# The zero-row check of a graph attention block: key sums as stationary operand, one piece per group

## The edit

The key sums, now masked into 32 columns per head group (head_mask is [P, 32], four columns of which are not zero), become the stationary operand, and 256 query columns the moving one. The four 256-column stretches of the 1024 queries go into four column tiles of the bank. One such piece per group, "z", comes behind both query halves; ScalarE copies its 128 x 256 result to SBUF (z_heads); a second new piece, "zt", turns it with two transposes of 128 x 128, and VectorE copies the four live columns of each tile to a_sum. In the schedule the pieces of a group take 4, 4, 4, 4, 1 and 1 units in the order k, k, q, q, z, zt, where they took 4, 4, 4, 1, 4, 1 in the order k, k, q, z, q, z.

```diff
--- before.py
+++ after.py
@@ -58,7 +58,7 @@
 VH = 2
 VW = D // VH
 TPV = 2
-KQZ = (("k", 0), ("k", 1), ("q", 0), ("z", 0), ("q", 1), ("z", 1))
+KQZ = (("k", 0), ("k", 1), ("q", 0), ("q", 1), ("z", 0), ("zt", 0))
 V = tuple(("v", i) for i in range(NT // TPV))
 BEFORE = KQZ + V[:2]
 LN = tuple(("ln", t) for t in range(NT))
@@ -82,8 +82,8 @@
 
 def schedule():
 
-    kqz = (4, 4, 4, 1, 4, 1)
-    pieces = pieces_of(0, V[2:], run(0, 2, 2)) + pieces_of(1, KQZ, run(7, 2, 3, 3, 1, 3, 1))
+    kqz = (4, 4, 4, 4, 1, 1)
+    pieces = pieces_of(0, V[2:], run(0, 2, 2)) + pieces_of(1, KQZ, run(7, 2, 3, 3, 3, 1, 1))
     for b in range(B):
         at = b * U
         pieces += pieces_of(b * G + 2, KQZ, run(at + 20, *kqz)) + pieces_of(b * VH + 1, V, run(at + 38, 3, 3, 3, 3))
@@ -214,10 +214,11 @@
         tree = sb("tree", [P, 512])
         leaf = sb("leaf", [P, 2, LEAF])
         adj_sum = sb("adj_sum", [P, NT])
-        head_mask = sb("head_mask", [P, HPG])
+        head_mask = sb("head_mask", [P, HD])
         k_sum = sb("k_sum", [P, 2, 2])
         k_total = sb("k_total", [P, 1])
-        k_heads = sb("k_heads", [P, 2, HPG])
+        k_heads = sb("k_heads", [P, 2, HD])
+        z_heads = sb("z_heads", [P, 2 * P])
         a_sum = sb("a_sum", [P, 2, NT, HPG])
         neg_max = sb("neg_max", [P, 2, PAIR])
         half_sum = sb("half_sum", [P, PAIR])
@@ -585,7 +586,7 @@
                 pool.wait_ge(s_evac, n + 1)
                 pool.tensor_tensor(k_total[:], k_sum[:, g % 2, 0:1], k_sum[:, g % 2, 1:2], ALU.add).then_inc(s_ktotal, 1)
                 pool.wait_ge(s_ktotal, g + 1)
-                pool.tensor_tensor(k_heads[:, g % 2, :], head_mask[:], k_total[:].to_broadcast([P, HPG]), ALU.mult
+                pool.tensor_tensor(k_heads[:, g % 2, :], head_mask[:], k_total[:].to_broadcast([P, HD]), ALU.mult
                                    ).then_inc(s_kheads, 1)
 
             def split(n, kind, g, i):
@@ -722,7 +723,7 @@
 
                 bank = bank_of(n)
                 if n < len(BEFORE):
-                    if kind in ("z", "v"):
+                    if kind in ("z", "zt", "v"):
                         pe.wait_ge(s_evac, n)
                     elif n >= 4:
                         pe.wait_ge(s_evac, n - 3)
@@ -757,11 +758,15 @@
                                        start=(k % len(steps) == 0), stop=(k % len(steps) == len(steps) - 1))
                 elif kind == "z":
 
-                    q_raw = raw[:, splits_before(NUMBER["q", g, i]) % RAWS, :]
                     pe.wait_ge(s_kheads, g + 1)
                     for j in range(NT // 2):
-                        mm = pe.matmul(bank[:, j * HPG:(j + 1) * HPG], q_raw[:, j * P:(j + 1) * P],
-                                       k_heads[:, g % 2, :], start=True, stop=True)
+                        q_raw = raw[:, splits_before(NUMBER["q", g, j // 2]) % RAWS, j % 2 * 2 * P:(j % 2 + 1) * 2 * P]
+                        mm = pe.matmul(bank[j * HD:(j + 1) * HD, 0:2 * P], k_heads[:, g % 2, :], q_raw, start=True, stop=True)
+                elif kind == "zt":
+
+                    pe.wait_ge(s_evac, n)
+                    for j in range(2):
+                        mm = pe.transpose(bank[:, j * P:(j + 1) * P], z_heads[:, j * P:(j + 1) * P], ident[:])
                 elif kind == "ln":
                     pe.wait_ge(s_xn, g * NT + i + 1)
                     for c in range(DC):
@@ -851,12 +856,15 @@
 
             def evacuate(n, kind, g, i):
 
-                if kind in ("out", "z"):
+                if kind in ("out", "zt"):
                     return
                 act.wait_ge(s_piece, n + 1)
                 if kind == "v":
                     act.copy(v_sb[:, g % VH, TPV * i:TPV * (i + 1), :], bank_of(n).rearrange("p (c n) -> p c n", n=VW)
                              ).then_inc(s_evac, 1)
+                    return
+                if kind == "z":
+                    act.copy(z_heads[:], bank_of(n)[:, 0:2 * P]).then_inc(s_evac, 1)
                     return
                 done = splits_before(n)
                 whole = raw[:, done % RAWS, :]
@@ -974,13 +982,12 @@
 
             def evacuate(n, kind, g, i):
 
-                if kind not in ("z", "out"):
+                if kind not in ("zt", "out"):
                     return
                 dve.wait_ge(s_piece, n + 1)
-                if kind == "z":
-                    rows = slice(i * NT // 2, (i + 1) * NT // 2)
-                    op = dve.tensor_copy(a_sum[:, g % 2, rows, :],
-                                         bank_of(n)[:, 0:PAIR * 2].rearrange("p (t h) -> p t h", h=HPG))
+                if kind == "zt":
+                    heads = bank_of(n)[:, 0:2 * P].rearrange("p (j t e) -> p t j e", j=2, e=HD)
+                    op = dve.tensor_copy(a_sum[:, g % 2].rearrange("p (t j) h -> p t j h", j=2), heads[:, :, :, 0:HPG])
                 elif g + 1 < B:
                     dve.wait_ge(s_xr[i % 2], 16 * (g * (NT // 2) + i // 2 + 1))
                     op = dve.tensor_tensor(x_res[:, i % 2, :], bank_of(n), x_res[:, i % 2, :], ALU.add)
```

## The program it belongs to

```python
q, k, v = (split_heads(h @ W.T) for W in (Wq, Wk, Wv))
a = jnp.einsum('bhnd,bhmd->bhnm', q, k) * scale + (adj + adj)[:, None]
row_nonzero = jnp.any(a != 0, axis=-1, keepdims=True)
a = jnp.where(row_nonzero, a, -jnp.inf)
p = jax.nn.softmax(a, axis=-1)
p = jnp.where(jnp.isnan(p), 0.0, p)
o = jnp.einsum('bhnm,bhmd->bhnd', p, v)
return x + o.transpose(0, 2, 1, 3).reshape(B, N, D) @ Wo.T
```

## Baseline

| quantity | value |
|---|---|
| median time | 2784.0 us |
| profiled execution: time, span | 2784.69 us, 2782.9 us |
| granted TensorE clock, mean | 0.997 of full speed |
| busy: TensorE, VectorE, ScalarE, GpSimd | 98%, 77%, 71%, 26% |
| chain that ended last: TensorE, VectorE, DMA, ScalarE | 88%, 8%, 2%, 1% |
| share of that chain: check's products (line 763) | 2% |
| scores of a unit (line 682) on that chain | 0.46 us |
| part of a projection (line 745, three matmuls) on that chain | 0.70 us |
| VectorE's copy of turned probabilities (line 928), mean | 687 ns |
| ScalarE's read of its accumulator (behind line 840), mean | 190 ns |

### Its profile

One profiled execution on the slowest core, in us unless ns is written; L12 is line 12 of the kernel. 1 busy time (PEld: TensorE's weight loads), 2 busy tenths in 40 slices (PEclk: granted clock), 3 DMA queues, 4 the chain that ended last, 5 costly groups with the idle time before them and its releaser, 6 DMA issues.

```text
span 2782.9 us, 60513 instructions
## 1 busy us (share of the span) xinstructions
PE 2729.9 (98%) x23360; PEld 2207.8 (79%) x23360; DVE 2153.7 (77%) x4173; ACT 1966.3 (71%) x3537; POOL 732.4 (26%) x1062
## 2 busy tenths in 40 slices
PE   6999999999999999999999999999999999999998
PEld 5787788877888788787788878887787877888776
DVE  4778878877787777777778877787777788787786
ACT  3777877777776777777767777777777777677674
POOL 3313324132231323323132221422224132241100
PEclk9999999999999999999999999999999999999999
DMA  5966566685576855768557785577755676665662
GB/s 175 292 203 185 139 173 199 184 244 171 160 200 200 245 149 167 219 187 237 160 162 202 213 235 159 154 203 229 206 163 167 202 221 201 168 188 153 195 183 70
DMA packets 270828, 526.14 MB, mean 189 GB/s; under 512 B 21456, under 2 KB 109520, under 8 KB 268496
## 3 DMA queue, kind: packets, MB, share of 16 engines
q1 hardware_dynamic: 270544, 522.28, 64.9%
HBM read 400.56 MB, written 121.63 MB: 188 GB/s over the span
## 4 chain that ended last, share of the span: by engine, by line
PE 88%; DVE 8%; DMA 2%; issue 1%; ACT 1%; SPq 0%; POOL 0%; POOLq 0%; DVEq 0%
PE ps L692 28%; PE ps L707 16%; PE ps L682 15%; PE ps L745 11%; PE ps L756 7%; PE ps L780 6%; DVE prob L918 4%; DVE probT L928 2%; PE ps L763 2%; PE ps L717 1%; DMA q_stack<-q_split 1%; PE ps L768 1%; DVE o_norm L996 1%; DMA k_stack<-k_split 0%; DVE x_res L986 0%
## 5 line engine op out<-in xcount | busy, mean ns | idle before, releaser
L918 DVE CUSTOM_DVE_ANT_0 prob<-ps,adj_sb 128x1024 f32<-128x1024 f32 x1024 | 1249.4, 1221 | 279.2 <-PE ps L682 268.9
L840 ACT ACTIVATE prob<-prob,neg_max 128x1024 f32<-128x1024 f32 x1024 | 1180.9, 1153 | 195.8 <-DVE neg_max L918 193.6
L692 PE MATMUL ps<-ident,prob 128*128 128x128 f32 x8192 | 1081.5, 274 | 16.9 <-DVE probT L928 8.9
L692 PEld LDWEIGHTS ps<-ident,prob 128*128 128x128 f32 x8192 | 944.7, 140 | 186.3 <-issue 34.7
L928 DVE COPY probT<-ps 128x512 f32<-128x512 f32 x1024 | 703.2, 687 | 301.7 <-PE ps L707 181.6
L849 ACT COPY probT<-ps 128x512 f32<-128x512 f32 x1024 | 599.0, 585 | 371.8 <-PE ps L692 274.8
L682 PE MATMUL ps<-k_stack,q_stack 128*128 128x512 f32 x2048 | 662.2, 404 | 15.4 <-DMA q_stack<-q_split 15.4
L707 PE MATMUL ps<-probT,v_sb 128*32 128x256 f32 x8192 | 468.6, 381 | 0.0
L745 PE MATMUL ps<-hT_hi,w_proj 128*128 128x512 f32 x1024 | 441.7, 435 | 0.0
L682 PEld LDWEIGHTS ps<-k_stack,q_stack 128*128 128x128 f32 x2048 | 356.7, 189 | 72.0 <-issue 15.1
L707 PEld LDWEIGHTS ps<-probT,v_sb 128*32 128x32 f32 x8192 | 253.1, 110 | 200.2 <-issue 46.3
(11 more groups left out here) (82 smaller groups left out, 1747.5 us busy)
## 6 DMA issues: line engine op xcount, KB each, us to landing
adj_sb<-in_adj SPq DMA_DIRECT2D x256, 512.0 KB, 4.4
q_stack<-q_split SPq DMA_DIRECT2D x256, 256.0 KB, 5.7
k_stack<-k_split SPq DMA_DIRECT2D x124, 512.0 KB, 8.1
k_split<-kf SPq DMA_DIRECT2D x64, 512.0 KB, 4.6
q_split<-qf SPq DMA_DIRECT2D x64, 512.0 KB, 5.7
w_proj<-w_split SPq DMA_DIRECT2D x62, 512.0 KB, 3.8
o_split<-o_hl SPq DMA_DIRECT2D x120, 256.0 KB, 6.2
x_ln<-in_x SPq DMA_DIRECT2D x116, 256.0 KB, 4.4
```

Source lines behind the costliest of these rows:

```text
L692: mm = pe.transpose(ps[:, 4 + half, c * P:(c + 1) * P], prob[:, u % DEEP, (4 * half + c) * P:(4 * half + c + 1) * P], ident[:])
L840: act.activation(prob[:, u % DEEP, :], prob[:, u % DEEP, :], ACT.Exp, bias=neg_max[:, n % 2, u % PAIR:u % PAIR + 1], scale=-1.0, accum_out ...
L918: dve.tensor_tensor_reduce(prob[:, u % DEEP, :], ps[:, 2 * (u % 2):2 * (u % 2) + 2, :].rearrange("p h m -> p (h m)"), adj_sb[:, tile % 2, ...
```

## Expected

TensorE was taken to set the pace, 2.03 us per plain unit, VectorE and ScalarE close behind. Of 1.0 us saved per group 0.5 is given back, so 0.5 us x 32 = 16 us gained: 2768 us, between 2755 and 2781.

## On the chip

New time over old: 0.995, so faster.

The changed kernel takes 2770.57 us (median of five runs, 2770.22 to 2771.19) against 2784.68 us for the kernel before, measured beside it. The ratio is 0.995 with an interval of 0.9937 to 0.9962: faster by 14.1 us, or 0.44 us for each of the 32 groups. The profiled execution has a span of 2768.4 us against 2782.9 before, at the same granted clock (0.997, so the 2.4 GHz level).

The account below looks back on a forecast made before the run.

Parts of the forecast that it names:

- 1.0 us per group saved on TensorE: Check on TensorE: old cost 1.8 us per group, replaced by new products and two transposes; 32 us in all 32 groups.
- 0.5 is given back: Two neighbouring check units behind the second query half: ScalarE's evacuation and new copy take back 0.5 us per group.
- the 0.55 of the forecast: New products on TensorE: eight instructions at the attention product's rate, about 0.45 us, with an edge 0.55.
- their 0.22: Two new transposes on TensorE: should cost as those of the reciprocals, 0.22 us.
- a slack that it did not name: ScalarE in the two check units: about 4.3 us needed even after using what slack there is.
- its 3.5 us for TensorE: The two check units on TensorE: 1.9 and 1.6 us long, 3.5 us together.
- 0.35 was estimated: ScalarE's new copy of the sums: less than 0.585 us for half the columns, estimated at 0.35 us.
- VectorE's pressure: VectorE's normalising in the two check units presses there too; no size given.
- The path to a slower kernel: ScalarE's whole 0.94 us of evacuations and the transposes' wait on the chain: 1.2 us per group against 1.0; slower 0.07.

## Looking back

### Why the prediction was right

The forecast was 2768 us, faster: 1.0 us per group saved on TensorE, of which 0.5 is given back because ScalarE is late behind the second query half, so 16 us gained. 2770.57 us was measured, 14.1 us gained. The direction and the mechanism hold, a saving on TensorE that arrives only in part. Both terms were too large by a fifth or more, and the second was put down to too few engines. That the sum came so close is in part luck: the saving was put about 6 us too high and what is given back about 4.5 us too high, and the two errors nearly cancelled.

**The main cause is the smaller price of the check on TensorE.** With the key sums as stationary operand in four column tiles, eight instructions take 0.57 us and two transposes 0.22 us per group, where the old products took two times 0.79. Keeping the old products and only moving them to the new place gave 2783.5 us against 2785.8 for the kernel before (ratio 0.9991, at most 0.19% faster), so the place brings about 2 us of the 14, at most 5. With the old products in the new place the chain stayed on TensorE through their two units, so the two evacuations by VectorE (0.165 us each) that became one (0.18 us) do not explain the gain either. The Trainium skill, in "TensorEngine Tiling (Array Packing)", section "Performance Considerations", lists a swap of stationary and streaming operand with fourfold column tiling for a right-hand side of 32 columns; here it had 4, and the trace agrees that the swap pays: 0.79 us for half of the queries became 0.57 for all of them.

**The saving on TensorE was taken as 1.0 us per group; it is about 0.8.** An old check costs 0.90 us in a unit that TensorE sets (0.79, and 0.11 that the scores behind it take longer), so 1.80 per group. This much was right. The new products cost 0.78, not the 0.55 of the forecast, which took eight of the 64 instructions of the product with V (0.45 of 3.59 us) and 0.1 for an edge. They take 0.57 for the instructions, 0.10 between the turn ahead and the first of them (in the order of time the turn starts at 483.31 us and takes 0.87 to the next instruction, the products start at 484.28), and again 0.11 in the scores behind. So the instructions themselves took more than their share of the long run, and there were two edges instead of one. The transposes cost their 0.22. So 1.80 - 1.00 = 0.80 us, or 26 us in 32 groups instead of 32.

**The time given back was taken as 0.5 us per group; it is 0.8 - 0.44 = about 0.36.** The forecast had no working for its 0.5. It added 2 x 1.93 + 0.585 + 0.35 = 4.8 us for ScalarE in the two units, came down to 4.3 for a slack that it did not name, and set 0.5 where 4.3 - 3.5 is 0.8; its 3.5 us for TensorE also left out the 0.22 us of the reciprocals' transposes, which stand in the first of the two units in half of the groups. Read directly, the second of the two units takes 1.98 us in the fourth group of a graph, where TensorE alone needs 0.87 + 0.22 + 0.46 = 1.55: 0.43 is given back. In the third group it is 1.86 - 1.55 = 0.31, and 0.18 in the unit behind; 0.11 was lost there with the old products in the same place too. That it is waits of TensorE, and not TensorE's own work, is shown twice. Leaving the whole check out of the changed kernel brought only 10.6 us (0.33 per group) although the check occupies TensorE for about 1.0 us per group; and doing the two transposes three times, 14 us more of TensorE in all, cost only 2.5 us, with the unit's length going from 1.98 to 1.99 us in the place where ScalarE is late.

**That ScalarE is what gives it back holds for three of the four groups of a graph.** In the second and the fourth group the two units are the third and fourth counted from a product with V, and the chain runs through ScalarE for 4.6 us on end; in the first they are the fifth and sixth, and it does so for 4.2 us. Its evacuation of the second query half (0.60 us), the new copy (0.375 us where 0.35 was estimated) and, in the third and fourth place, the copy of the reciprocals come on top of 1.93 us of steady work per unit. In the third group VectorE is late. Just ahead of its second unit it has the statistics of the next graph's layer norm (0.69 us, line 970) and its normalising (0.42 us, line 1003); the first group has the normalising in the same place without the statistics, and there ScalarE is the late one. That the statistics make the difference was read from the trace; no run moved them. Moving the new copy from ScalarE to VectorE shortened the fourth unit by 0.32 us, but left the total at 2771.8 us: in the fourth group VectorE then took back 0.29 two units later, and in the third the unit behind the sixth grew by 0.38. So neither engine alone holds the saving back. The prediction named VectorE's pressure in passing and gave it no share. The Trainium skill, in "TensorEngine Tiling (Array Packing)", section "Performance Considerations", says that tiling speeds TensorE but not the evacuation of PSUM, which may become the bound. The trace agrees in part: of the 4.6 us on ScalarE 1.8 are evacuations of PSUM (0.60, 0.46, 0.26 and 0.50 us) and 2.4 the two exponentials.

**The path to a slower kernel**, 2790 us, wanted all of ScalarE's evacuations on the chain (0.94 us and the wait of the transposes) with no slack. It did not happen: the evacuations came to 0.60 + 0.375 us, but both units together were 2.32 + 1.98 = 4.30 us long in the fourth group (the 4.3 that was forecast) and 2.11 + 1.86 = 3.97 us in the third.

### What to carry to other kernels

A piece of TensorE work in a pipelined loop is worth its length only down to the point where another engine's steady work per step fills the step: here 1.91 and 1.93 us on VectorE and ScalarE against 2.03 on TensorE leave only about 0.1 us per plain unit, so any unit made shorter than that runs into them. Before a piece is made cheaper, add up what every engine has in the same steps, evacuations included; and price a short piece by a short piece in the profile, with its edges ahead and behind, not by its share of a long run. Doing a suspect operation three times is a cheap way to see whether its time is hidden.

### What was not expected

In the third group of a graph the check costs nothing any more in the changed kernel: by one trace each, with the check left out of the changed kernel its two units and the next took 2.08 + 1.62 + 2.74 = 6.44 us, with it 2.11 + 1.86 + 2.47 = 6.44. The eight instructions of the old check, with four moving columns each, took 0.79 us, hardly less than the eight of a turn with 128 columns (0.87), and more than the new eight with 256 columns and 128 x 32 weights (0.57). So the number of moving columns did not set their price here; whether the count of instructions or the size of their weights did is open, as no run took the two apart.
